# Two graph layers on 106,250 edges: the attribute products of layer 1 in plain fp32 on three row groups of TensorE, in place of products of bf16 parts

**Trace summary.** One profiled execution on the slowest core, in us unless ns is written; L12 is line 12 of the kernel. 1 busy time (PEld: TensorE's weight loads), 2 busy tenths in 40 slices (PEclk: granted clock), 3 DMA queues, 4 the chain that ended last, 5 costly groups with the idle time before them and its releaser, 6 DMA issues. The chain is left out here.

```text
span 3665.6 us, 81375 instructions
## 1 busy us (share of the span) xinstructions
PE 2912.3 (79%) x17380; PEld 1959.9 (53%) x17380; DVE 2928.0 (80%) x4980; ACT 2396.8 (65%) x5055; POOL 2169.5 (59%) x2168
## 2 busy tenths in 40 slices
PE   0657777777777777733899999999999999968885
PEld 0345555555555555521455555555555555547774
DVE  5689999999999999984577777777777777767776
ACT  8345555555555555543677777777777777768885
POOL 2167777777777777712677767776777777710001
PEclk9989999999999999977999999999999999989998
DMA  5655444444445545413677777777777777747773
GB/s 176 180 157 144 144 141 137 144 143 145 141 140 143 144 143 145 121 48 103 203 232 233 230 234 230 235 233 230 229 232 233 231 234 232 232 130 203 202 202 88
DMA packets 438076, 654.97 MB, mean 179 GB/s; under 512 B 86885, under 2 KB 267807, under 8 KB 438018
## 3 DMA queue, kind: packets, MB, share of 16 engines
q1 hardware_dynamic: 288962, 306.79, 29.3%
q0 software_dynamic: 98304, 268.57, 25.0%
q10 hardware_dynamic: 50752, 78.99, 6.1%
HBM read 549.94 MB, written 103.95 MB: 178 GB/s over the span
## 5 line engine op out<-in xcount | busy, mean ns | idle before, releaser
L1322 POOL DMA_INDIRECT l_G<-rows_d,l_sidx x1024 | 1052.0, 1027 | 452.5 <-issue 242.7
L901 POOL DMA_INDIRECT l_G<-rows_d,l_sidx x1024 | 1014.9, 991 | 330.3 <-issue 305.0
L969 PE MATMUL l_accp<-l_we,l_ohe 128*128 128x256 f32 x2048 | 495.0, 386 | 0.0
L925 PE MATMUL l_A<-ident,l_G 128*128 128x128 f32 x1024 | 172.9, 293 | 373.0 <-DVE l_oht L1072 318.4
L1450 ACT ACTIVATE l_h<-l_H,l_cols 128x512 f32<-128x512 f32 x512 | 347.8, 679 | 89.5 <-PE l_H L1369 78.9
L969 PEld LDWEIGHTS l_accp<-l_we,l_ohe 128*128 128x128 f32 x2048 | 378.6, 195 | 42.5
L997 ACT ACTIVATE l_qe<-l_A 128x512 f32<-128x512 f32 x256 | 153.1, 598 | 323.5 <-PE l_A L928 323.5
L925 PEld LDWEIGHTS l_A<-ident,l_G 128*128 128x128 f32 x1024 | 112.2, 145 | 472.0 <-issue 243.3
L1568 DVE TENSOR_TENSOR big<-l_SC,l_b 128x512 f32<-128x512 f32 x256 | 177.1, 692 | 218.8 <-PE l_SC L1386 208.0
L1732 PE MATMUL ag_accp<-ag_msg,ag_pick 128*128 128x128 f32 x2048 | 289.2, 288 | 73.1 <-ACT ag_msg L1716 34.0
L1386 PEld LDWEIGHTS l_SC<-big,l_h 128*128 128x128 f32 x2048 | 263.7, 192 | 146.7 <-issue 139.8
(11 more groups left out here) (203 smaller groups left out, 6719.5 us busy)
## 6 DMA issues: line engine op xcount, KB each, us to landing
l_raw<-in_ea_dram SPq DMA_DIRECT2D x1024, 64.0 KB
msg_d<-l_msg ACTq DMA_DIRECT2D x256, 256.0 KB
ag_msg<-msg_d SPq DMA_DIRECT2D x256, 256.0 KB, 2.9
l_G<-rows_d,l_sidx POOLq DMA_INDIRECT x2048, 3.2
l_lo<-mark_d SPq DMA_DIRECT2D x256, 128.0 KB, 2.9
l_lo<-code_d SPq DMA_DIRECT2D x256, 128.0 KB
l_fd<-dst_d SPq DMA_DIRECT2D x256, 96.0 KB, 3.4
l_pd<-dst_d SPq DMA_DIRECT2D x256, 96.0 KB
```

What stands on the lines that cost most here:

```text
L901: nc.gpsimd.indirect_dma_start(out=G[:, s, j, :], out_offset=None, in_=rows_d[0][:, :], in_offset=bass.IndirectOffsetOnAxis(ap=sidx[:, hal ...
L925: nc.tensor.matmul(av[:, j, :], G[:, s, j, 0:C], ident[:, :], is_transpose=True, start=(j == 0), stop=False, skip_group_check=True)
L969: last = nc.tensor.matmul(accp[b][:, 0:2 * C], oh_e[:, b, j, :], we_t[:, b, j, :], start=(j == 0), stop=(j == TJ - 1), skip_group_check=True)
L1322: nc.gpsimd.indirect_dma_start(out=G[:, s, j, :], out_offset=None, in_=rows_d[1][:, :], in_offset=bass.IndirectOffsetOnAxis(ap=sidx[:, hal ...
```

**Starting point.**

| what | value |
| --- | --- |
| median of 3 runs | 3666.61 us |
| profiled execution, own time | 3667.46 us |
| its span | 3665.6 us, mean granted clock 0.958 |
| TensorE matmul busy | 2912.3 us (79%) |
| TensorE weight load busy | 1959.9 us (53%) |
| VectorE busy | 2928.0 us (80%) |
| ScalarE busy | 2396.8 us (65%) |
| GpSimd busy | 2169.5 us (59%) |
| moved by DMA | 654.97 MB |

**Task.**

```python
x_src = node_features[src]
h = silu(edge_attr @ fc1 + b1)              # H1: 32 rows -> 128
h = silu(h @ fc2 + b2)                      # H2
scale = h @ fc3 + b3                        # SC
msg = silu(x_src @ W_node * scale + edge_sh @ W_sh)      # edge_sh @ W_sh: 16 rows -> 128
alpha_in = concatenate([x_src[:, :64], node_features[dst, :64], edge_attr], axis=-1)
a = silu(alpha_in @ aW1 + ab1)              # A1: node parts + 32 attribute rows -> 128
a = silu(a @ aW2 + ab2)                     # A2
a = a @ aW3 + ab3                           # LG: 8 heads
alpha_mean = softmax(a, axis=0).mean(axis=1, keepdims=True)
agg = segment_sum(msg * alpha_mean, dst, num_segments=N)
out = layernorm(node_features + agg @ W_out)
```

**Modification.** The bf16 parts of the attributes are gone, in the first stage (16 rows) and in layer 1's loop (32 rows), and so are those of their three weight matrices. The raw fp32 attributes are loaded into one tile: the 32 rows at partitions 0 to 31 and again at 32 to 63, the 16 rows at 64 to 79; the weights lie likewise. H1 is one fp32 matmul of 32 rows, A1's attribute part another at partitions 32 to 63, and the 16-row product is four fp32 matmuls at partitions 64 to 79. H1 now comes behind the transposes and the one-hot products, next to the other two.

```diff
-                w_fc1 = sb("l1_fc1", [4 * EA, 2, C], BF16, st)
-                w_aw1 = sb("l1_aw1", [4 * EA, 2, C], BF16, st)
-                w_sh_t = sb("l1_wsh", [4 * SH, 2, C], BF16, st)
...
+                w_in = sb("l1_win", [2 * EA + SH, C], F32, st)
+                OF_H, OF_A, OF_SH = slice(0, EA), slice(EA, 2 * EA), slice(2 * EA, 2 * EA + SH)
...
-                            for k in range(4):
-                                sp.dma_start(raw_t[k * EA:(k + 1) * EA, s % 2, :], ea32[:, bass.ds(off, IT)]).then_inc(raw_here[s % 2], 16)
-                            sp.dma_start(sh_t[0:3 * SH, s, :], sh_d[:, bass.ds(off, IT)]).then_inc(ld[s], 16)
-                            sp.dma_start(sh_t[3 * SH:4 * SH, s, :], sh_d[0:SH, bass.ds(off, IT)]).then_inc(ld[s], 16)
+                            for t in (OF_H, OF_A):
+                                sp.dma_start(in_t[t, s, :], ea32[:, bass.ds(off, IT)]).then_inc(ld[s], 16)
+                            sp.dma_start(in_t[OF_SH, s, :], ea16[:, bass.ds(off, IT)]).then_inc(ld[s], 16)
...
-                            nc.tensor.matmul(H1[:, :], w_fc1[:, 0, :], ea_t[:, g, :], start=True, stop=False)
-                            nc.tensor.matmul(H1[:, :], w_fc1[0:LAST, 1, :], ea_t[0:LAST, g, :], start=False, stop=True).then_inc(h1p, 1)
                             pe.wait_ge(gat[s], 16 * TJ * (lp + 1))
...
                             for k in range(3):
                                 nc.tensor.matmul(A1[:, :], pd_t[:, s, k * C:(k + 1) * C], oht[:, g, :],
                                                  start=False, stop=False, skip_group_check=True)
-                            nc.tensor.matmul(A1[:, :], w_aw1[:, 0, :], ea_t[:, g, :], start=False, stop=False,
-                                             skip_group_check=True)
-                            nc.tensor.matmul(A1[:, :], w_aw1[0:LAST, 1, :], ea_t[0:LAST, g, :], start=False, stop=True,
+
+                        def inputs(lap, u, d):
...
+                            if after(i, 1):
+                                pe.wait_ge(h1s, i)
+                            nc.tensor.matmul(H1[:, :], w_in[OF_H, :], in_t[OF_H, s, :], start=True, stop=True).then_inc(h1p, 1)
+                            nc.tensor.matmul(A1[:, :], w_in[OF_A, :], in_t[OF_A, s, :], start=False, stop=True,
                                              skip_group_check=True).then_inc(a1p, 1)
...
                             for j in range(TJ):
-                                nc.tensor.matmul(SP_[:, j, :], sv[0:3 * SH, j, :], w_sh_t[0:3 * SH, 0, :], start=True, stop=False)
-                                last = nc.tensor.matmul(SP_[:, j, :], sv[:, j, :], w_sh_t[:, 1, :], start=False, stop=True)
+                                last = nc.tensor.matmul(SP_[:, j, :], sv[:, j, :], w_in[OF_SH, :], start=True, stop=True)
                             last.then_inc(sh_ready, 1)
...
                         def step(lap, u):
                             first(lap, u, 3)
+                            inputs(lap, u, 3)
                             attributes(lap, u, 0)
...
                             silu(lap, u, 3, a1p, a1s, a2p, a1_t, A1, 1)
-                            middle(lap, u, 5)
                             silu(lap, u, 2, h2p, h2s, scp, h2_t, H2, 2)
                             second_silu(lap, u, 2)
-                            high(lap, u, 6)
...
                         def step(lap, u):
-                            remain(lap, u, 5)
                             onehot(lap, u, 4)
                             message(lap, u, 0)
-                            low(lap, u, 5)
```

In `prepare` the eight chunks of splitting (`feed` on VectorE, `one` and `two` on ScalarE, a subtraction on GpSimd, 24 stores to `sh_d`) are taken out, and the loads of the raw indices come first:

```diff
-                        for n in range(slots):
-                            load(n)
+                        for k, v in enumerate((src_pad[0:EP], dst_pad[1:EP + 1])):
+                            for g in range(2):
+                                m = min(P, EP // IT - g * P)
+                                sp.dma_start(raw[0:m, k, g, :], v[g * P * IT:(g * P + m) * IT].rearrange(
+                                    "(c e) -> c e", e=IT)).then_inc(s_raw, 16)
```

More of the change, by code:

```diff
@@ L203, in factors, with norm_vector @@
             nc.vector.tensor_tensor(stats[:, 3, span(q)], stats[:, 0, span(q)], stats[:, 2, span(q)], ALU.mult).then_inc(ready, 1)
-        def norm_vector(eng, chain, source, to_act, from_act, stats, target, relu, feed):
+        def norm_vector(eng, chain, source, to_act, from_act, stats, target, relu):
             def link(ins):
@@ L366, in prepare @@
         def prepare():
[L369 to L379, removed]
+            STEPS = HALF + 2
             CHOICE_AT, FIRST_AT, SECOND_AT, PE_FIRST, PE_SECOND = 8, 16, 22, 11, 18
@@ L383, in prepare @@
                 free = big[:, NBT * C:2 * NBT * C]
[L384 to L388, removed]
+                raw = free[:, 0:4 * IT].bitcast(I32).rearrange("p (k g e) -> p k g e", k=2, g=2)
+                here_f = free[:, 4 * IT:4 * IT + EQ]
+                bias = free[:, 4 * IT + EQ:4 * IT + EQ + 3 * C]
+                assert 4 * IT + EQ + 3 * C <= NBT * C
                 before = sb("pr_before", [P, EQ], I32, st)
@@ L438, in prepare @@
                 s_h = sem("pr_h", st)
[L439 to L444, removed]
                 done_with.extend([s_in, s_raw, s_x, s_w, s_const, s_chain, s_rows, s_here, s_edge, s_side, s_count, s_total, s_table, s_out, s_items,
-                                  s_back, s_choice, s_chosen, s_took, s_var, s_root, s_h, s_one, s_rest, s_two, s_three]
-                                 + s_load + s_store)
+                                  s_back, s_choice, s_chosen, s_took, s_var, s_root, s_h])
                 (wcat, turn, product, turned, evict, high, remain, middle, low, _, store_rows, store_dst,
@@ L476, in _ @@
                         sp.dma_start(code_d.rearrange("(p q) -> p q", q=EQ), code[:, :]).then_inc(s_out, 16)
[L477 to L497, removed]
@@ new lines, in _ @@
+                        sp.wait_ge(s_table, 2)
+                        for g in range(2):
+                            sp.dma_start(items_d[g * P:(g + 1) * P, :], table[:, g, :]).then_inc(s_items, 16)
+                            for d, v in ((base_d, base), (chunk_d, chunk)):
+                                sp.dma_start(d[g * P:(g + 1) * P].rearrange("(p k) -> p k", k=1),
+                                             v[:, g:g + 1]).then_inc(s_items, 16)
+                        sp.wait_ge(s_items, 96)
@@ L498, in _ @@
+                        sp.dma_start(items_row[:, :], items_d.rearrange("(a i) k -> a (i k)", a=1)).then_inc(s_back, 16)
+                        sp.dma_start(base_bc[:, :], base_d.partition_broadcast(P)).then_inc(s_back, 16)
+                        sp.dma_start(chunk_bc[:, :], chunk_d.partition_broadcast(P)).then_inc(s_back, 16)
                         sp.wait_ge(s_back, 48)
                         sp.wait_ge(s_out, 32)
-                        for k in range(slots):
-                            sp.wait_ge(s_store[k], 48 * len(range(k, N_CH, slots)))
@@ L516, in _ @@
                         nc.gpsimd.memset(table[:, :, :], 0).then_inc(s_const, 1)
[L517 to L521, removed]
                     @block.tensor
@@ L553, in _ @@
                         act.dma_start(bias, b0cat.partition_broadcast(P)).then_inc(s_w, 16)
[L555 to L567, removed]
                         def sides(k):
@@ L576, in _ @@
                         act.wait_ge(s_here, 1)
[L577 to L583, removed]
+                        for k in range(6):
+                            sides(k)
                         norm_scalar(act, stats, s_var, s_root)
-                        two(4)
-                        sides(9)
-                        two(5)
+                        for k in range(6, 10):
+                            sides(k)
                         turned(act, 0)
                         turned(act, 1)
-                        for n in range(6, N_CH):
-                            two(n)
                         for g in range(STEPS):
@@ L609, in link @@
                             dve.wait_ge(s_chain, chain[1])
[L611 to L623, removed]
                         dve.wait_ge(s_in, 32)
@@ L632, in _ @@
                         nc.vector.tensor_scalar(here_f, here[:, :], 0.5, None, ALU.add).then_inc(s_here, 1)
-                        feed()
                         dve.wait_ge(s_x, 32)
-                        norm_vector(dve, chain, X[:, :, :], s_var, s_root, stats, H[:, :, :], True, feed)
+                        norm_vector(dve, chain, X[:, :, :], s_var, s_root, stats, H[:, :, :], True)
                         nc.vector.tensor_copy(stats[:, 0, 0:1], stats[:, 0, 0:1]).then_inc(s_h, 1)
-                        for n in range(2):
-                            feed()
                         dve.wait_ge(s_raw, 64)
@@ L709, in _ @@
                                     took(h, 1)
-                        if not LOW_ON_POOL:
-                            finish_low(N_CH - 1)
```

(101 more changed lines are left out.)

34 lines of the change are left out of this document (2 added, 32 removed).

**Predicted.** The prediction took TensorE to bound layer 1's edge loop, with GpSimd's gathers the next limit near. Its sum was 3667 - 100 + 10 - 18 - 7 = 3552 us, range 3475 to 3625 us.

**After the run.** Faster: a run takes 2.9% less time than it did.

The changed kernel takes 3558.7 us (median of 8 runs, 3551.16 to 3563.92) against 3665.2 us of the kernel before (median of 8, 3659.38 to 3678.39): ratio 0.9707, 95% interval 0.9692 to 0.9722, 107 us less. The profiled execution has a span of 3565.1 us and a mean granted clock of 0.948, lower than the 0.958 of before.

What follows compares the result with a forecast made beforehand.

Steps and rivals of the forecast that it cites:

- The reading of the overlap: Layer 1's edge loop: three fp32 products on separate row groups overlap, about 1.1 us together instead of 2.7 us.
- The term of the loop: Layer 1's edge loop: TensorE saves 0.4 us per item, 256 times, about 100 us.
- The term of the stalls: Layer 1's gathers on GpSimd: those waiting for H1's activation start later, since H1 follows the transposes; 10 us lost.
- The term of the first stage: First stage: splitting of the 16-row attributes goes, 25 us of ScalarE and 18 us of VectorE; about 18 us saved.
- The term of the weights: Layer 1's weights: their cutting and placing goes, saving some 7 us more.

**Why the prediction was right, and where two of its terms were not.**

The forecast was 3552 us, the measured time 3558.7 us. The main cause is the overlap of the three fp32 products on three row groups. With one edit that makes each of them span all 80 rows and leaves the rest, the group takes 2.60 us per item instead of 1.10 and the kernel 3842 us (one run), 171 us slower than before the change instead of 107 us faster.

- **The reading of the overlap was right.** The forecast took it from another product of the same kernel: the four fp32 products of the heads, on separate column groups, took 1.04 us together where one alone takes 0.86. It assumed that row groups with outputs in three banks behave alike. They do; the first halves of all three start within 0.02 us. The Trainium skill, TensorE: Matmul & The Clock Gate, Part 3 (The mechanism), says that tiles of different row groups overlap, with starts some 4 ns apart; the trace agrees on the overlap, has the starts about 10 ns apart, and shows it for fp32 products in two halves as well, where the halves of one product lie 0.5 us apart and let the other products in between.
- **The term of the loop came out right, 100 us forecast and about 103 us without stalls, but two of its sizes were off and met.** The forecast set the old products at 1.5 us per item and the new group at 1.1 us with the way into and out of the small tiles. With the gathers held back less, so that TensorE never stood, layer 1's stage was 123 us shorter than before the change. Some 19 us of this are the earlier start (first gather to first one-hot product 15.8 us in the changed kernel against 35.1 us), so 103 us are the items, 0.40 us each. The overlapped products cost 1.10 us, and 0.09 us each on the way into and out of the row groups, measured against the kernel without them, so 1.28 us. But the old products cost more than 1.5 us as well: from 2000 to 3000 us their starts give 1.59 us per item (0.04 us of it a wait for gathers), and the product behind them took 0.93 us where it takes 0.86 us in the kernel that spans all rows, 1.67 us together. Both sizes were some 0.17 us too low, and that they cancel in the difference is luck. The Trainium skill, TensorEngine Tiling (Array Packing), Key Properties, says that a change of the tiling mode drains TensorE; the 0.09 us on either side fit that.
- **The term of the stalls failed: 10 us forecast, 62 us measured (55 us in a second trace of the changed kernel).** The forecast took the 10 us for gathers that wait for H1's activation, which the change makes later. The waits on H1's and H2's activations are 1.5 us in 1000 us of the changed kernel; the one on A1's is 66.2 us. The forecast also compared two averages, 5.0 us per item for GpSimd's gathers against 5.4 us for TensorE, and saw slack. But TensorE needs 4.99 us for two items of four, and 5.4 and 6.2 us for the two beside which parts of the head products are made, so on two items of every four GpSimd, with 1.25 us from gather to gather, is no faster. It also copies an index table every 8 items (1.2 us with the wait behind it) and pauses 2.1 to 2.8 us at every 88th gather. Three of an item's four gathers wait for activations of an item only two or three back, so GpSimd has no lead to spend on this. A pause of 2.38 us left TensorE standing for 2.71 us and then running at half clock; the late activation then held GpSimd for 3.03 us. The eleven longest stalls each come 7 to 8 us behind one of the eleven such pauses. In the loop TensorE stood 33 us for gathers, and 55 us ran at half clock, which costs 27 us. Holding the gathers back on items two older took 58 us from the changed kernel (ratio to the kernel before 0.9550 in place of 0.9707), and changed nothing in the kernel before (1.0005).
- **The term of the first stage failed in the other direction: 18 us forecast, 41 us measured.** It counted the instructions taken out on VectorE and ScalarE. What it missed is the order of ScalarE: the square root that the norm needs stood behind copies, sign passes and waits, and VectorE idled 20.0 us for it against 1.65 us in the changed kernel. Some 17 us of this can be put down to the order alone, which the change altered with the splitting: 45 of the 50 sign passes stood ahead of the square root before and 30 do now, at 1.12 us each. No run changes the order without the splitting, so how the 41 us divide between the two isn't shown. Two more costs belonged to the splitting: the norm's squares took 9.97 us beside GpSimd's subtractions and 6.83 us without, and one of VectorE's subtractions took 4.93 us instead of 1.90. With the old first stage put back the whole took 28 us more with the stalls in the loop, and 37 us more without them.
- **The term of the weights was small and low: 7 us forecast, 19 us measured**, the start of the first one-hot product behind the first gather (35.1 us before, 15.8 us after), as TensorE's first products of layer 1 had waited for VectorE's cutting, 18 placing transfers and then the split attributes, 36.3 us of standing still by its row.

The forecast's terms were -100 + 10 - 18 - 7 = -115 us; the traces show -103 + 62 - 41 - 19 = -101 us, which is the difference of the two spans (the medians are 107 us apart; the profiled run of the changed kernel lay 8 us above its median). So the mechanism of the main term was right, but the total was also right because the errors met, which is luck: 52 us too little for the stalls against 3, 23 and 12 us too little saved in the other terms.

What stays open: why GpSimd pauses at every 88th gather of layer 1 and in layer 0 only at three gathers 352 apart (four times 88; 1.2 to 1.4 us, in the kernel before and in the changed one), how the first stage's gain divides between the splitting and ScalarE's order, and why the aggregation is 7 us shorter when the old first stage goes before the new loop.

**What to carry to other kernels.**

Here small-row products in fp32 did not have to be split into bf16 parts for speed: put on separate row groups and issued next to each other, three of them took 1.10 us together where one after another took 2.60 us, and the splitting work, its stores and its loads went as well. One after another they were slower than the split ones (171 us more for the whole), so the gain hangs on the overlap. When a stage's limit moves close to a second engine, don't compare averages: look at the shortest step of the first engine, the longest hiccup of the second, and how many items of lead the holds allow between them. Holds that cost nothing before a speed-up (ratio 1.0005 with the gathers held back on items two older) cost 58 us after it.

**What the runs showed of the hardware that was not expected.**

GpSimd's gather stream in layer 1 pauses at every 88th gather, in every kernel that was run; its length is 1.3 to 2.0 us before the change (there mixed with its holds), 2.1 to 2.8 us after it (3.6 us once), 3.2 to 4.6 us with the products over all rows and 1.4 to 1.9 us with looser holds. No wait in the traces explains it; layer 0's stream has such pauses too, but only at every 352nd gather. TensorE's granted clock was at the lower of its two levels, 1.2 GHz, after many of the stalls: behind 2.71 us of standing still the one-hot products took 1.49 us instead of 0.81. It wasn't so after each of them: behind 2.24 us at 2719.5 us they took 0.81 us. Over 20 us around such stalls the mean clock was as low as 0.83:

```profile
2320.00:2340.00 20.00, 20.00 (x133) 12.99 (x132) 10.21 (x21) 11.19 (x19) 13.24 (x14) 1.00 0.80 215
2340.00:2360.00 20.00, 17.03 (x85) 10.08 (x82) 5.80 (x10) 9.36 (x15) 12.17 (x13) 0.83 0.60 168
2360.00:2380.00 20.00, 20.00 (x130) 13.20 (x132) 10.48 (x22) 11.12 (x18) 14.35 (x17) 1.00 0.73 209
```

These are busy times per 20 us of the changed kernel; the columns are the stretch, its length, the busy time of PE, PEld, DVE, ACT and POOL with their instruction counts, PEclk, DMA share and GB/s; the second row holds one stall, and its lower clock lasts on after TensorE works again.
